# ScalarE's copy of attention's result made between the two exponentials of the next unit's second tile

### Which function is being tuned?

```
# x: (4, 56, 56, 256) float32; 8 heads of 32 channels; T = 56*56 = 3136 tokens per image
x = x + _L0_conv_ref(_gn(x), w_qkv, w_proj)      # softmax attention over the 3136 tokens
x = x + _L1_conv_ref(_gn(x), Wf, bf, Wg, bg, Wh, bh)   # sigmoid attention along rows
# inside _L0_conv_ref:
attn = jnp.einsum('bnqd,bnkd->bnqk', q * scale, k * scale)
attn = jax.nn.softmax(attn, axis=-1)
out = jnp.einsum('bnqk,bnkd->bnqd', attn, v)
```

### What was edited?

The copy of the previous unit's attention result out of its bank stands after both exponentials of tile 1 before the change, and between them with it. Waits, operands and number of instructions are the same.

```diff
                         copy_sums(act, nc.scalar.copy, v, (n + 1) % 2)
-                    exp(into, slice(3 * (n % 2), 3 * (n % 2) + 3), slice(1, HG))
                     if u and kt == LAG - 1:
                         copy_out(act, nc.scalar.copy, u - 1, (u - 1) % 2, (u - 1) // 2, NK + first_step(u))
+                    exp(into, slice(3 * (n % 2), 3 * (n % 2) + 3), slice(1, HG))
```

### What did one profiled run look like?

One profiled execution on the slowest core, in us unless ns is written; L12 is line 12 of the kernel. 1 busy time (PEld: TensorE's weight loads), 2 busy tenths in 40 slices (PEclk: granted clock), 3 DMA queues, 4 the chain that ended last, 5 costly groups with the idle time before them and its releaser, 6 DMA issues.

```text
span 3023.3 us, 76964 instructions
## 1 busy us (share of the span) xinstructions
PE 2950.8 (98%) x32460; PEld 1385.9 (46%) x32460; DVE 2774.8 (92%) x2013; ACT 2690.7 (89%) x3443; POOL 436.7 (14%) x580
## 2 busy tenths in 40 slices
PE   7998999999999999999999999999999999997999
PEld 6887333333333333333333333333333333335887
DVE  5764999999999999999999999999999999997654
ACT  5655999999999999999999999999999999993555
POOL 2222011111111111111111111111111111114220
PEclk9999999999999999999999999999999999998999
DMA  8789332243224323422342234223422334224532
GB/s 308 302 313 358 97 57 49 53 125 60 47 54 126 55 49 54 127 53 52 54 125 51 57 54 125 51 57 54 125 51 57 54 60 111 57 48 146 157 94 74
DMA packets 147263, 302.58 MB, mean 100 GB/s; under 512 B 22104, under 2 KB 119344, under 8 KB 145904
## 3 DMA queue, kind: packets, MB, share of 16 engines
q1 hardware_dynamic: 122512, 208.51, 20.2%
q0 software_dynamic: 24416, 89.28, 17.9%
HBM read 118.22 MB, written 103.80 MB: 73 GB/s over the span
## 4 chain that ended last, share of the span: by engine, by line
PE 42%; ACT 28%; issue 21%; DVE 6%; POOL 1%; DMA 0%; ACTq 0%; DVEq 0%; POOLq 0%; SPq 0%
ACT b_prob L1607 27%; PE b_out L1367 15%; PE b_scores L1349 13%; DVE b_total L1426 3%; PE c_bank L267 2%; PE c_bank L269 2%; PE c_bank L268 2%; DVE b_other L1426 1%; PE b_scores L1396 1%; PE a_bank L267 1%; PE b_scores L1359 1%; POOL a_xn_low L552 1%; ACT b_prob_tail L1607 1%; PE a_bank L269 1%; PE a_bank L268 1%
## 5 line engine op out<-in xcount | busy, mean ns | idle before, releaser
L1607 ACT ACTIVATE b_prob<-b_scores 128x448 f32<-128x448 f32 (+1 forms) x2688 | 2292.4, 918 | 25.2 <-PE b_scores L1349 16.9
L1367 PE MATMUL b_out<-b_prob,b_v_st 128*32 128x448 f32 x10752 | 1288.1, 551 | 0.2 <-ACT b_prob L1607 0.2
L1349 PE MATMUL b_scores<-b_q_st,b_k_st 32*128 32x448 f32 x16128 | 1187.8, 395 | 8.4 <-issue 5.2
L1426 DVE TENSOR_TENSOR b_other<-b_other,b_prob 128x1792 f32<-128x1792 f32 x560 | 1129.4, 2017 | 6.2 <-DVE b_total L1426 0.5
L1349 PEld LDWEIGHTS b_scores<-b_q_st,b_k_st 32*128 32x128 f32 x16128 | 667.5, 183 | 1007.2 <-ACT b_prob L1607 887.0
L1426 DVE TENSOR_TENSOR b_total<-b_total,b_prob 128x1792 f32<-128x1792 f32 x560 | 1127.2, 2013 | 0.0
L1367 PEld LDWEIGHTS b_out<-b_prob,b_v_st 128*32 128x32 f32 x10752 | 218.1, 108 | 421.9 <-issue 416.6
L1749 POOL DMA_DIRECT2D b_total<-b_prob_tail x55 | 46.6, 848 | 1217.9 <-DVE b_total L1426 852.5
L994 ACT ACTIVATE c_fg<-c_bank,c_bias_fg 32x224 f32<-32x224 f32 x112 | 49.2, 440 | 102.4 <-PE c_bank L899 100.3
L612 DVE SCALAR_TENSOR_TENSOR a_parts<-a_bank,a_parts 128x448 fp32r<-128x448 f32 x112 | 69.8, 623 | 62.0 <-ACT a_parts L508 62.0
L1422 DVE TENSOR_TENSOR b_total<-b_prob 128x1792 f32<-128x1792 f32 x56 | 112.9, 2015 | 12.8 <-ACT b_prob L1607 12.8
(11 more groups left out here) (148 smaller groups left out, 2196.3 us busy)
## 6 DMA issues: line engine op xcount, KB each, us to landing
b_total<-b_other POOLq DMA_DIRECT2D x55, 896.0 KB, 6.4
q_scratch<-a_parts SPq DMA_DIRECT2D x56, 448.0 KB, 7.3
k_scratch<-a_parts SPq DMA_DIRECT2D x56, 448.0 KB, 7.1
b_q_st<-q_scratch SPq DMA_DIRECT2D x56, 448.0 KB, 3.6
b_total<-b_prob_tail POOLq DMA_DIRECT2D x55, 448.0 KB, 6.6
a_x_in<-in_x SPq DMA_DIRECT2D x28, 448.0 KB, 7.8
xT_scratch<-a_xT SPq DMA_DIRECT2D x4, 3136.0 KB, 10.3
att_scratch<-b_att SPq DMA_DIRECT2D x56, 224.0 KB, 2.0
```

Source lines behind the costliest of these rows:

```text
L1349: last = nc.tensor.matmul(scores[:, bank_of(side, h), 0:CW], k_st[g][ks][rows, cols], q_st[rows, slot, qs, :], start=n == 0, stop=n == len ...
L1367: last = nc.tensor.matmul(out_ps[h * HD:(h + 1) * HD, 0:CW], v_st[g][:, of, h * HD:(h + 1) * HD], probs[:, h, :], start=first, stop=done)
L1426: nc.vector.tensor_tensor(out, out, prob[:, ring(kt)], ALU.add).then_inc(added, 1)
L1607: nc.scalar.activation(into[:, to, :], scores[:, of, 0:CW], ACT.Exp, bias=-SHIFT).then_inc(exps, 1)
```

### How fast was the old version?

| what | before |
|---|---|
| median of 3 runs | 3027.4 us |
| profiled execution, its own time | 3025.13 us |
| span in the trace | 3023.3 us |
| mean granted TensorE clock | 0.991 |
| TensorE busy | 2950.8 us (98%) |
| VectorE busy | 2774.8 us (92%) |
| ScalarE busy | 2690.7 us (89%) |

### What was predicted before the run?

The prediction took a chain through TensorE and ScalarE to set the pace at unit changes: 0.52 us of waiting and 0.43 of copying, 0.95 us, times 55 is 52 us; 3027.4 + 52 gives 3079 us, between 3066 and 3091.

### What happened to the run time?

Change in run time: +1.5%.

| what | before | after |
|---|---|---|
| median | 3026.99 us (4 runs) | 3071.78 us (3065.71 to 3072.73, 4 runs) |
| ratio, 95% interval | 1 | 1.0147 (1.0129 to 1.0164) |
| profiled execution, its own time | 3025.13 us | 3071.76 us |
| span in the trace | 3023.3 us | 3069.9 us |
| mean granted TensorE clock | 0.991 | 0.991 |

The change makes the kernel slower by 44.8 us, 1.5%. No engine works longer by more than 6 us; the rest of the time is waiting.

A forecast was written before the change was run, and what follows sets the result against it.

The forecast's parts named there:

- The copy was free where it stood: Behind tile 1's exponentials: copy lies in the row sums' shadow, costs nothing; removing it only lengthens ScalarE's 0.26 us idle.
- The wait: Between tile 1's exponentials: the copy must wait for the old unit's last values, some 0.52 us per unit change.
- The copy's length: Between tile 1's exponentials: from the copy's start to the large exponential behind it, 0.43 us per unit change.
- The sum over the units: Over 55 unit changes: 0.95 us later each, 52 us in all, with no lead on TensorE to win it back.
- The step that was left out: Behind the last unit: nothing given back, the whole 52 us added to 3027.4 us, giving 3079 us.
- The rival in the prediction: In the units: VectorE, 92% busy, holds the pace through the probability ring; ScalarE slack takes the delay; 3027 us, same 0.04.
- its sign: Whole kernel: slower, with chance 0.94, against 0.04 for the same and 0.02 for faster.

### Why was the prediction right?

The main cause, shown by the runs: tile 1's second exponential lies on the path that sets the pace of a unit change (it ends, the row sums start on TensorE, ScalarE copies them, tile 3's scores start), and the change puts the copy of the result ahead of that exponential, which delays it 55 times by a wait for TensorE and by the length of the copy. TensorE's idle time ahead of the row sums rose from 7.2 to 58.9 us, and the kernel from 3027.0 to 3071.8 us.

- **The copy was free where it stood.** The prediction took it to lie in the shadow of the row sums (ScalarE would have waited for them in that time anyway), so that taking it away wins nothing. With the copy cut to 8 of 448 columns in its old place the kernel took 3025.35 us beside 3025.54 (ratio 1.0000, 0.9991 to 1.0010). Right.
- **The wait.** Predicted: 0.52 us until the old unit's last values are done. The profile after shows the copy starting 0.12 us behind their end, with 0.41 us of ScalarE standing idle; the other 0.1 us is the end of the first exponential, which the second one overlaps when nothing holds it up. With the wait alone between the exponentials, and the copy behind both of them, the units took 30.1 us more (0.55 us each) and the kernel 21 us. Right.
- **The copy's length.** Predicted: 0.43 us. With a copy of the same form alone between the exponentials the units took 24.1 us more (0.44 us each) and the kernel 20 us. Right. Its distance to the exponential behind it is some 0.1 us less than its duration of 0.53 us. The Trainium skill, "ScalarE: Activation LUTs", section "What ACT_TABLE_LOAD costs", says that back-to-back ACTIVATEs overlap by about 93 ns; the traces agree (exponentials of 1.29 and 0.54 us together take 1.73 us) and show it for a copy ahead of an exponential too (0.53 us of duration, 0.41 to 0.43 us from start to start, so 0.10 to 0.12 us).
- **The sum over the units.** Predicted 52 us, and the stretch from the first to the last tile scores grew by 50.9 us. Nothing was won back within a unit: the row sums still start 1.34 us after the exponential and tile 3's scores 1.67 us after them. Measured one by one the wait and the copy make 30.1 + 24.1 = 54.2 us; the 3 us between that and 50.9 were not traced to a cause.
- **The step that was left out.** The prediction carried 52 us to the end of the kernel (3079 us) and so came out 7 us high. Behind the last unit 6.4 us come back. VectorE had fallen further behind the exponentials with every unit, by about 0.07 us, and its last additions held up the final row sums; with slower units it keeps up, and these sums start 8.8 us after the last scores and not 12.7. The three other kernels with lengthened units, by 15, 24 and 30 us in all, have those 8.8 us as well, and the one with the small copy, whose units kept their length, has 12.8. So 0.28 us more per unit is enough for the backlog to go, and a longer delay wins back no more. The row sums themselves take 0.7 us less, at a higher granted clock, and the rest of the kernel 1.8 us less. In that rest TensorE's busy time falls by 1.7 us (258.9 to 257.2), with a granted clock of 1.00 and not 0.86 in its first 15 us, so the clock is the likely cause of it; no run separates it.
- **The rival in the prediction**, that VectorE, 92% busy, sets the pace and swallows the delay, did not come true for the units, though it was nearer than 92% says: in the units VectorE was 99.3% busy. Its backlog stayed within the ring of eight probability buffers, with 1.30 us to spare at the nearest, so ScalarE never waited for it. The rival holds for the tail alone: 3.9 us there.

The prediction saw VectorE's 92% only as a danger to its sign. The row of the kernel before that pointed to the give-back was there to be read: 6.30 us that TensorE waited for VectorE ahead of the final row sums. What one unit hides as a backlog is paid once, at the end.

The other place that was tried shows how narrow the shadow is. With the copy one tile later, between the exponentials of tile 2, the exponential of tile 1 is not delayed, but the new unit's first values, which need the bank that is being copied, wait for it: 0.25 us in the unit change looked at, 0.28 us per unit on average, 3035.85 us in all.

### What carries over to other kernels?

In an engine's queue, an instruction is placed well when the engine would be waiting there anyway; look at the idle time in front of the next instruction that waits before moving anything (here 0.26 us with the copy in place, about 0.6 us with the copy cut down). An instruction that is moved ahead of another takes its waits along, and on the path it costs wait and length together: here 0.52 + 0.43 us by the sum, times 55, and 50.9 us measured. If such a delay falls on all units alike, look also at what the last unit leaves to the other engines, since a backlog there gives part of the time back once. And read an engine's busy share in the stage that matters: 92% over the whole kernel was 99.3% in the units.

### What did the runs show of the hardware?

After TensorE had stood idle behind the last unit, it ran at its lower clock for a while in both kernels, and for longer in the one with the longer idle time. Stretches of the kernel before, then after (the last unit's end, the final row sums, what follows; columns as in the tables of stretches before: length, busy times of TensorE, weight loads, VectorE, ScalarE, GpSimd, then granted clock, DMA share, GB/s):

```profile
2727.20:2739.90 12.70, 6.21 (x44) 2.04 (x37) 12.70 (x9) 5.31 (x7) 9.49 (x1) 0.95 0.19 55
2739.90:2744.50 4.60, 4.60 (x24) 0.96 (x24) 2.13 (x5) 0.00 (x0) 4.60 (x3) 0.50 0.38 103
2744.50:2760.00 15.50, 12.57 (x48) 9.48 (x45) 7.61 (x16) 2.41 (x3) 5.56 (x3) 0.86 0.52 161
```

```profile
2780.20:2789.00 8.80, 6.16 (x40) 2.01 (x32) 8.80 (x6) 5.28 (x7) 5.62 (x1) 0.98 0.13 31
2789.00:2792.90 3.90, 3.89 (x25) 0.96 (x25) 2.17 (x5) 0.00 (x0) 3.90 (x2) 0.61 0.54 162
2792.90:2808.00 15.10, 12.24 (x55) 9.42 (x52) 8.70 (x19) 2.42 (x3) 6.30 (x4) 1.00 0.54 165
```

After 6.30 us of idle time the granted clock was 0.50, the 1.2 GHz level of the two, throughout the 24 final matmuls, which took 4.6 us, and still 0.86 on average behind them. After 2.46 us of idle time it was 0.61 on average, they took 3.9 us, and over the 15 us behind them it was 1.00. The kernel with the extra copy alone had nearly the same idle time, 2.48 us, and ran all 24 of these matmuls at a granted clock of 1.00, in 2.3 us; with the wait alone, after 2.46 us, the first eight ran at 563 to 776 ns and the other sixteen at 931 to 954 ns. So about the same idle time was followed by the lower clock in one kernel and not at once in another. The waits of about 1.1 us that the change put ahead of the row sums did not lower it: over all units the granted clock stayed at 1.00.
